# A routed-experts stage: expert words into registers ahead, the last octet's router in pieces, one meeting fewer per stage boundary

## What was changed

`sem` no longer adds an `all_engine_barrier` after clearing a stage's semaphores, except after the first attention; the next stage takes semaphores of other numbers than those just cleared. The words of group 0 are read into registers by TensorE in the last slots of the second attention, two per slot, those of group 1 after tiles 40, 44 and 48. The last octet's router is cut into pieces (`vector_newton` into `vector_aggr`, `vector_guess` and three `vector_root`, and so on, with the same operations in the same order), put beside tiles 2 to 34 where it stood beside tiles 3 to 20. Its scatters go one ahead of every second tile's store from tile 24 on, where all eight stood ahead of tile 16's.

```diff
+    def sem(self, ctx, reused=False):
+        sems, cleared = [], self.cleared
 
         def clear():
             self.nc.clear_and_free_semaphores(sems)
-            self.nc.all_engine_barrier()
+            if reused:
+                self.nc.all_engine_barrier()
+            self.cleared = [] if reused else [sem.num for sem in sems]
 
         def make(name):
-            sems.append(self.nc.alloc_semaphore(name=name))
+            num = [n for n in self.nc.free_semaphores if n not in cleared][0]
+            sems.append(self.nc.alloc_semaphore(name=name, num=num))
             return sems[-1]
...
+    def tensor_word(self, pe, g, w):
+
+        if w == 0:
+            pe.wait_ge(self.s["packed"], 3 * g + 3)
+        self.word[g, w] = pe.value_load(self.words[g][0:1, w:w + 1], min_val=0, max_val=2 ** 24 - 1)
...
-        sb, sem = c.sb(ctx), c.sem(ctx)
+        sb, sem = c.sb(ctx), c.sem(ctx, reused=True)
...
+                if o == OCTETS and j >= 2:
+                    for w in range(2 * (j - 2), min(2 * (j - 1), (R.groups[0].tiles + 7) // 8)):
+                        R.tensor_word(pe, 0, w)
...
+    SCATTERS = range(24, 24 + 2 * 2 * OP, 2)
...
-                if n == 16:
-                    for m in range(2 * OP):
-                        R.pool_scatter(pool, LAST, m)
+                if n in SCATTERS:
+                    R.pool_scatter(pool, LAST, SCATTERS.index(n))
                 store_tile(n)
...
-                    R.vector_newton(dve, LAST)
-                elif n == 5:
-                    R.vector_rows(dve, LAST)
-                elif n == 9:
+                if n == 2:
+                    R.vector_aggr(dve, LAST)
+                    R.vector_guess(dve, LAST)
+                elif n in (3, 4, 6):
+                    R.vector_root(dve, LAST, (3, 4, 6).index(n))
+                elif n in (7, 8):
+                    R.vector_rows(dve, LAST, range(2 * (n - 7), 2 * (n - 6)))
+                elif n == 12:
                     R.vector_logits(dve, LAST, ROUTE)
-                    R.vector_top(dve, LAST, 0)
-                elif n == 10:
-                    R.vector_top(dve, LAST, 1)
-                elif n == 11:
-                    R.vector_sums(dve, LAST)
+                    R.vector_max(dve, LAST, 0)
                 elif n == 14:
-                    R.vector_dest(dve, LAST, ROUTE)
+                    R.vector_taken(dve, LAST, 0)
+                elif n == 15:
+                    R.vector_max(dve, LAST, 1)
                 elif n == 16:
-                    R.vector_ends(dve, 1, ROUTE)
-                elif n == 17:
-                    R.vector_table(dve, 1)
-                elif n == 20:
+                    R.vector_taken(dve, LAST, 1)
+                elif n in (18, 19):
+                    R.vector_sums(dve, LAST, range(2 * (n - 18), 2 * (n - 17)))
+                elif n == 22:
+                    R.vector_picked(dve, LAST, ROUTE)
+                elif n == 23:
+                    R.vector_where(dve, LAST)
+                elif n == 24:
+                    R.vector_to(dve, LAST)
+                elif n == 26:
+                    R.vector_filled(dve, 1, ROUTE)
+                elif n == 27:
+                    R.vector_prefix(dve, 1, 0)
+                elif n == 28:
+                    R.vector_prefix(dve, 1, 1)
+                    R.vector_prefix(dve, 1, 2)
+                elif n == 30:
+                    R.vector_past(dve, 1)
+                elif n == 31:
+                    R.vector_line(dve, 1)
+                elif n == 34:
                     R.vector_words(dve, 1, ROUTE)
...
-                if n == 6:
+                if n == 9:
                     R.scalar_second(act, LAST)
-                elif n == 7:
+                elif n == 10:
                     R.scalar_turned(act, LAST, XT[:])
-                elif n == 12:
+                elif n == 18:
                     R.scalar_ratio(act, LAST)
...
-            word, expert = {}, {}
+            expert = {}
 
             def expert_of(n):
                 g, i = TILES[n]
-                if i == 0:
-                    pe.wait_ge(R.s["packed"], 3 * g + 3)
-                if i % 8 == 0:
-                    word[g] = pe.value_load(R.words[g][0:1, i // 8:i // 8 + 1], min_val=0, max_val=2 ** 24 - 1)
-                return (word[g] >> (3 * (i % 8))) & 7
...
-                if q > 2:
+                if q > 3:
                     pe.wait_ge(R.s["turned"], LAST + 1)
...
+                if n == 10:
+                    pe.wait_ge(s["x_lo"], 4)
                     R.tensor_turn(pe, LAST, XT)
-                elif n == 8:
+                elif n == 11:
                     R.tensor_logits(pe, LAST, ROUTE)
-                elif n == 13:
+                elif n == 21:
                     R.tensor_rank(pe, LAST, ROUTE)
-                elif n == 15:
+                elif n == 25:
                     R.tensor_count(pe, 1, ROUTE)
-                elif n == 19:
+                elif n == 32:
                     R.tensor_line(pe, 1, ROUTE)
+                elif n in (40, 44, 48):
+                    R.tensor_word(pe, 1, (n - 40) // 4)
```

More of the change, by code:

```diff
@@ L105, in __init__ @@
         self.stored = keep.enter_context(nc.semaphore("out_stored"))
+        self.cleared = []
     def sb(self, ctx):
@@ L119, in bank @@
         return ctx.enter_context(self.nc.psum_tensor(name, shape, F32))
-    def sem(self, ctx):
-        sems = []
+    def sem(self, ctx, reused=False):
+        sems, cleared = [], self.cleared
         def clear():
             self.nc.clear_and_free_semaphores(sems)
-            self.nc.all_engine_barrier()
+            if reused:
+                self.nc.all_engine_barrier()
+            self.cleared = [] if reused else [sem.num for sem in sems]
         def make(name):
-            sems.append(self.nc.alloc_semaphore(name=name))
+            num = [n for n in self.nc.free_semaphores if n not in cleared][0]
+            sems.append(self.nc.alloc_semaphore(name=name, num=num))
             return sems[-1]
@@ L204, in __init__ @@
         self.quads = Quads(self.groups)
+        self.word = {}
     def constants_pool(self, pool):
@@ L342, in group_of, with vector_aggr, vector_guess @@
         return 0 if r in GROUPS[0] else 1
+    def vector_aggr(self, dve, r):
+        c, s = self.c, self.s
+        for p in range(OP):
+            dve.bn_aggr(c.stats[:, OP * r + p, :], c.bn[:, OP * r + p, :]).then_inc(s["aggr"], 1)
     def vector_newton(self, dve, r):
+        self.vector_aggr(dve, r)
+        self.vector_guess(dve, r)
+        for turn in range(3):
+            self.vector_root(dve, r, turn)
+    def vector_guess(self, dve, r):
         c, s = self.c, self.s
         a, y, z = (self.newton[:, n, :] for n in range(3))
-        for p in range(OP):
-            dve.bn_aggr(c.stats[:, OP * r + p, :], c.bn[:, OP * r + p, :]).then_inc(s["aggr"], 1)
         n = 12 * r
@@ L358, in vector_newton, with vector_root, vector_rows @@
                           ).then_inc(s["newton"], 1)
[L359 to L368, removed]
+    def vector_root(self, dve, r, turn):
+        s = self.s
+        a, y, z = (self.newton[:, n, :] for n in range(3))
+        n = 12 * r + 3 + 3 * turn
+        dve.wait_ge(s["newton"], n)
+        dve.scalar_tensor_tensor(z, a, -0.5, y, ALU.mult, ALU.mult).then_inc(s["newton"], 1)
+        dve.wait_ge(s["newton"], n + 1)
+        dve.tensor_tensor(z, z, y, ALU.mult).then_inc(s["newton"], 1)
+        dve.wait_ge(s["newton"], n + 2)
+        dve.scalar_tensor_tensor(y, z, 1.5, y, ALU.add, ALU.mult).then_inc(s["newton"], 1)
+    def vector_rows(self, dve, r, tiles=range(OP)):
         c, s, rows, y = self.c, self.s, self.rows[r % RB], self.newton[:, 1, :]
-        dve.wait_ge(s["newton"], 12 * r + 12)
-        need(dve, self.scattered[r % RB], 16 * 2 * OP * (r // RB))
-        for p in range(OP):
+        if tiles[0] == 0:
+            dve.wait_ge(s["newton"], 12 * r + 12)
+            need(dve, self.scattered[r % RB], 16 * 2 * OP * (r // RB))
+        for p in tiles:
             t = OP * r + p
@@ L376, in vector_rows @@
                                      ALU.subtract, ALU.mult)
-        last.then_inc(s["x_hat"], 1)
+        if tiles[-1] == OP - 1:
+            last.then_inc(s["x_hat"], 1)
     def tensor_turn(self, pe, r, bank):
@@ L411, in vector_top, with vector_max @@
     def vector_top(self, dve, r, k):
+        self.vector_max(dve, r, k)
+        self.vector_taken(dve, r, k)
+    def vector_max(self, dve, r, k):
         s, logits, eq = self.s, self.logits, self.eq
@@ L421, in vector_top, with vector_taken @@
         dve.tensor_tensor(eq[:], eq[:], over(self.order[:], OP, 1), ALU.mult).then_inc(s["top"], 1)
+    def vector_taken(self, dve, r, k):
+        s, logits, eq = self.s, self.logits, self.eq
+        n = 11 * r + 6 * k
         dve.wait_ge(s["top"], n + 3)
@@ L434, in vector_top, with vector_sums, vector_either @@
                               ).then_inc(s["ratio"], 1)
```

(85 more changed lines are left out.)

## The computation

```python
x = x + tanh(g_xattn[0]) * L0_xattn(ctx, layernorm(x), mask)
x = x + tanh(g_ffn[0]) * L0_ffn(layernorm(x))
x = x + tanh(g_xattn[1]) * L1_xattn(ctx, layernorm(x))
x = x + tanh(g_ffn[1]) * L1_ffn(layernorm(x))
# L1_ffn
logits = xf @ router_w.T                        # 4096 tokens, 8 experts
top_w, top_i = top_k(softmax(logits), 2)
top_w = top_w / sum(top_w)
h = silu(einsum('nd,ehd->neh', xf, w_gate)) * einsum('nd,ehd->neh', xf, w_up)
y = einsum('neh,edh->ned', h, w_down)           # weighted by top_w and summed over the two
```

## Where the time went without the edit

| what | value |
| --- | --- |
| median of 3 runs | 1474.17 us |
| lowest, highest | 1471.81, 1474.20 us |
| the profiled execution's own time | 1472.28 us |
| its span | 1470.6 us |
| mean granted TensorE clock | 0.984 |
| PE busy | 1373.7 us (93%) |
| DVE busy | 952.0 us (65%) |
| ACT busy | 1014.6 us (69%) |
| POOL busy | 524.2 us (36%) |

### Profiler output for the unedited kernel

One profiled execution on the slowest core, in us unless ns is written; L12 is line 12 of the kernel. 1 busy time (PEld: TensorE's weight loads), 2 busy tenths in 40 slices (PEclk: granted clock), 3 DMA queues, 4 the chain that ended last, 5 costly groups with the idle time before them and its releaser, 6 DMA issues. The chain is left out here.

```text
span 1470.6 us, 33705 instructions
## 1 busy us (share of the span) xinstructions
PE 1373.7 (93%) x12029; PEld 1170.4 (80%) x12029; DVE 952.0 (65%) x2358; ACT 1014.6 (69%) x2019; POOL 524.2 (36%) x516
## 2 busy tenths in 40 slices
PE   5888699999999999999999999997999999979995
PEld 5787588888888888888888888876788888757874
DVE  6998766766766766667677666544355555557555
ACT  4887578677677676776776776655788888745552
POOL 4111454322322321423223222312334555554764
PEclk9999899999999999999999999999999999999998
DMA  7300799960000000000000000004000000013336
GB/s 219 96 1 1 152 171 95 64 72 2 2 2 2 2 2 2 2 2 2 2 2 2 2 2 2 1 1 131 1 30 9 16 16 16 22 44 79 92 103 186
DMA packets 124980, 60.46 MB, mean 41 GB/s; under 512 B 41945, under 2 KB 120241, under 8 KB 124690
## 3 DMA queue, kind: packets, MB, share of 16 engines
q1 hardware_dynamic: 120274, 48.92, 18.8%
q0 software_dynamic: 4544, 9.38, 1.9%
HBM read 28.84 MB, written 29.44 MB: 40 GB/s over the span
## 5 line engine op out<-in xcount | busy, mean ns | idle before, releaser
L1325 DVE SCALAR_TENSOR_TENSOR hidden<-psU,b_cols,gelu 128x512 f32<-128x512 f32 x256 | 191.4, 750 | 168.8 <-ACT gelu L1448 106.4
L1448 ACT ACTIVATE gelu<-psG,b_cols 128x512 f32<-128x512 f32 x256 | 176.5, 689 | 103.1 <-PE psG L142 91.2
L1274 POOL TENSOR_TENSOR combine_sum<-combine_sum,combineT 128x512 f32<-128x512 f32 x48 | 63.4, 1322 | 294.8 <-ACT combineT L1462 294.8
L1301 POOL TENSOR_TENSOR dispatchT<-dispatchT,dispatch_inv 128x512 f32<-128x512 f32 x64 | 67.8, 1059 | 232.6 <-DVE dispatch_inv L1427 232.6
L1582 PE MATMUL psU<-w_down,hidden 128*64 128x128 f32 x2048 | 123.4, 273 | 0.0
L1582 PE MATMUL psDown<-w_down,hidden 128*64 128x128 f32 x2048 | 122.7, 273 | 0.0
L1835 POOL TENSOR_TENSOR probs<-probs,row_sum 128x512 f32<-128x512 f32 x64 | 66.3, 1036 | 143.7 <-DVE row_sum L1948 143.4
L1582 PEld LDWEIGHTS psU<-w_down,hidden 128*64 128x64 f32 x2048 | 113.2, 137 | 1.3 <-issue 1.2
L1582 PEld LDWEIGHTS psDown<-w_down,hidden 128*64 128x64 f32 x2048 | 113.9, 137 | 0.1
L2012 ACT ACTIVATE probs<-psS,neg_max 128x128 f32<-128x128 f32 x256 | 91.4, 385 | 22.7 <-DVE neg_max L1945 22.4
L140 PE MATMUL psG<-slots_hi,w_gate_hi 128*128 128x512 f32 x256 | 106.0, 414 | 0.0
(11 more groups left out here) (400 smaller groups left out, 3614.4 us busy)
## 6 DMA issues: line engine op xcount, KB each, us to landing
sorted_x<-empty_rows SPq DMA_DIRECT2D x1, 12736.0 KB, 86.8
tile_rows<-sorted_x SPq DMA_DIRECT2D x78, 65.0 KB, 1.9
sorted_x<-empty_rows SPq DMA_DIRECT2D x1, 4544.0 KB, 31.8
expert_ys<-expert_y SPq DMA_DIRECT2D x16, 256.0 KB, 5.0
x<-in_x SPq DMA_DIRECT2D x8, 256.0 KB, 5.9
ctx<-in_ctx SPq DMA_DIRECT2D x8, 256.0 KB, 5.9
w_gate_raw<-in_L_ffn_Wg SPq DMA_DIRECT2D x1, 2048.0 KB, 10.5
w_up_raw<-in_L_ffn_Wu SPq DMA_DIRECT2D x1, 2048.0 KB, 15.7
```

The source lines that it names most:

```text
L1301: pool.tensor_tensor(e[:], e[:], over(rb[:], SEQ, 2), ALU.mult).then_inc(s["eb_normed"], 1)
L1325: dve.scalar_tensor_tensor(hid[e][:, half, :], U[half][:], bcol[:, 1, 4 * ch + 2 * e + half:][:, 0:1], gel[half][:], ALU.add, ALU.mult).th ...
L1448: act.activation(gel[half][:], G[half][:], ACT.Gelu, bias=bcol[:, 0, 4 * ch + 2 * e + half:][:, 0:1]).then_inc(s["gelu"], 1)
```

## Forecast, written ahead of the run

TensorE was taken to set the last stage's time, short of work where VectorE's chains route the last octet. Meetings 2.3, words 1 and router 2 us summed to 5.3 us off: 1468.9 us, range 1465.0 to 1472.5.

## On the chip

The edit hardly moved the run time (-0.3%).

The whole change took **1468.01 us** (median of 8 runs, 1466.18 to 1470.68) against 1473.80 us of before (8 runs, 1471.81 to 1475.43): a ratio of 0.997, 95% interval 0.9961 to 0.9979, that is 4.4 us by the ratio and 5.8 us by the medians. The prediction had 1468.9 us.

The account below looks back on a forecast made before the run.

Parts of the forecast that it names:

- Meetings: Two inner stage boundaries and the kernel's end lose their second all-engine meeting: about 2.3 us, counted in full at the last boundary.
- Words: Group 0's six later reads save some 0.3 us each, 1.8 us, less 0.8 us in the attention's last slots: net 1 us.
- the first word: Its read stands in a 2.62 us gap; taking it out only lengthens TensorE's wait for the second quad's rows: nothing.
- Router in pieces: Last octet's routing: the slice at 1338 lacks 1.3 us, its neighbours an estimated 1 us more; nearly all won, 2 us.
- The strongest way to slower: Seven loads stall TensorE in the attention's tail, scatters delay stores and group 1's rows: 8 us lost, 4 won, 1478 us.

## Afterwards

### Why the prediction came out right, and which step was wrong

The forecast was 5.3 us less and 1468.9 us; measured were 4.4 us by the ratio and 1468.01 us. That the sum fits is luck: of its three terms the meetings gave a little less than forecast, the words over twice as much, and the router's pieces, nearly half of the sum, nothing that can be measured. **The main cause: the missing second meetings and the word reads taken out of group 0's tiles. The two together, without the router's pieces, gave 0.9969 of before (0.9956 to 0.9981), the whole change 0.9970 (0.9961 to 0.9979).**

Starts of tiles (the first gate product of each) in the profiled executions, read from TensorE's timelines, in us from the first transposition of the last stage:

| kernel | tile 10 | tile 20 | tile 22 | tile 77 |
| --- | --- | --- | --- | --- |
| before | 22.46 | 41.94 | 45.22 | 134.41 |
| before, no exponential | 23.58 | 42.08 | 45.37 | 134.63 |
| meetings alone | 24.18 | 43.67 | 46.96 | 135.93 |
| words alone | 22.87 | 41.84 | 45.14 | 132.40 |
| meetings and words | 22.78 | 41.60 | 44.88 | 132.15 |
| whole change | 20.64 | 37.47 | 44.78 | 132.81 |
| router's pieces alone | 21.52 | 38.67 | 44.51 | 134.14 |
| whole, no exponential | 20.92 | 37.67 | 41.50 | 129.48 |

The kernels with no exponential leave it out of the last octet's weights, with a copy in its place, so that ScalarE loads no table there.

*Meetings, forecast 2.3 us (0.9 at each of two inner boundaries, 0.5 at the end).* The profiles show 0.7 us less idle time ahead of the second attention (3.1 to 2.4), 0.6 ahead of the last stage (2.4 to 1.8) and 0.55 at the end (from the start of VectorE's last two adds to the end of the span 5.43 us before, 4.88 after): 1.9 us. Alone they were timed at 1.0 us, with an interval from 0.3 slower to 2.4 us faster that holds this sum. The mechanism was right, the size a little high, because the 0.9 us was read from the wrong meeting: the one that starts at 156.1 us is that after the first attention, which the change keeps. Those taken out were shorter, as the one ahead of the last stage (line 128 of before from 1312 to 1316 us; count, ns, first to last start):

```profile
L128 SPq DRAIN  x1: 7/7/7, 1314.4 to 1314.4; - x1
...
L128 SPq EVENT_SEMAPHORE  x1: 17/17/17, 1315.0 to 1315.0; - x1
```

That is 0.65 us, and the one at 992.4 us took as long. At the end two were taken out and not one, of 0.5 us each.

*Words, forecast 1 us net: nothing for the first word, 0.3 us for each of six others, 0.8 us back in the attention's tail.* The six others were taken at the idle time that the rows show. The read costs 0.55 us, from 0.69 to 0.14 us between the starts of transpose and gate product, because without a read the product starts ahead of the end of the transpose before it, and with one it does not. From tile 10 to tile 77, where five of the six stood (at tiles 16 to 48), the kernel with the words alone is 2.4 us shorter than before (109.53 against 111.95), the kernel with meetings and words 2.4 us shorter than the one with the meetings alone (109.37 against 111.75). Group 1's three reads only moved, as forecast. In the attention's tail TensorE is now the last at the meeting by 0.3 us (its drain at 1315.3, VectorE's at 1315.0), but the stretch from the second attention's first product to the last stage's first did not grow: 319.09 us with meetings and words against 319.11 with the meetings alone, 322.12 with the words alone against 321.98 before. So next to none of the 0.8 us was given back, and the term is 2.4 us and not 1. Timed alone it was 1.5 us (0.3 to 2.8). Together with the meetings' 1.9 us that makes 4.3 us, and the two together were timed at 4.6 us.

That the first word brings nothing came true, but not for the reason given, a longer wait for the second quad's rows. With the words alone that wait stayed (0.83 us against 0.81), and the second quad's transposition came 6.31 us after the first one and no longer 7.20. What it gained was lost again, as the clock rose later in that execution (windows of before, then of the kernel with the words alone; the clock stands behind the five engines):

```profile
1322.50:1325.00 2.50, 2.50 (x15) 1.86 (x15) 1.16 (x3) 1.48 (x4) 1.89 (x3) 1.00 0.43 109
```

```profile
1322.50:1325.00 2.50, 2.50 (x9) 1.91 (x8) 1.25 (x3) 1.34 (x3) 1.89 (x3) 0.50 0.43 112
```

The later rise also came with the words where they were: the kernel before without the exponential, with the first word read in place, also has 0.50 there, and stands at 23.58 us at tile 10, 0.7 us behind the words alone. With the clock alike, the reads taken out of the start thus seem to be worth some 0.7 us; one profile of each does not show it.

*Router in pieces, forecast 2 us, "nearly all is won". This is the step that failed.* The stretch from 1338 to 1348 us lacked TensorE time (8.34 us busy of 10), and the prediction put that down to VectorE's chains alone. In the same stretch ScalarE loaded its tables for the exponential and back, 1.28 us each; without them the stretch is busy 8.87 us, so most of the lack was VectorE's. The pieces did fill the stretch: by tile 20 the whole change is 4.1 us ahead of meetings and words alone (37.47 against 41.60), more than forecast. At tiles 20 to 22 it loses nearly all of it (7.31 us for two tiles, 3.28 before), since the exponential now comes at tile 18, where the tiles run without slack. Without the exponential those two tiles take 3.83 us. Before, the loads cost 1.3 us as timed (0.9991, interval to 1.0001) and 0.9 us from tile 10 to tile 77 in the profiles; in the whole change 4.3 us as timed (0.9941 against 0.9970) and 3.3 us at the last tile. From tile 22 to tile 77 the kernels with words and pieces take a further 0.7 us (88.0 against 87.3 without the pieces), with the exponential or without; what causes that, no run shows. The last tile of the whole change starts at 132.81 us against 132.15 without the pieces: nothing won. A part of the loads' price is the clock: behind the stop, products take 0.63 us for 0.40. In the kernel with the pieces alone TensorE waits 1.85 us at the same place, but the products behind it take 0.39 us and its two tiles 5.84 us; in three profiles with the words ahead as well (the whole change, and it with a meeting put back at either place) the two tiles take 7.3 to 7.4 us. That fits the 1.6 us which the pieces gained alone (0.4 to 2.9) and did not gain beside the others, but a handful of profiles is no proof.

*The strongest way to slower*, reads that stall TensorE in the attention's tail and late scatters that hold back group 1's rows, did not show: no longer attention, and no wait of TensorE for group 1's rows.

What stays open: the parts alone gave 0.07, 0.10 and 0.11%, and meetings and words together 0.31%. The intervals, some 0.09% to either side, allow for plain addition of the first two (1.9 and 2.4 us by the profiles), but do not show it. In the profiles the meetings alone are 1.4 us behind meetings and words at tile 10 (24.18 against 22.78), having waited 2.47 us for the second quad's rows where the other waited 0.85; whether that wait belongs to the first word's read in place, one profile of each cannot tell. The clock of the second attention's start was a candidate. The first 20 us of that stage in before, in the kernel with meetings and words, and in the whole change (windows, the clock stands behind the five engines):

```profile
990.00:1010.00 20.00, 14.45 (x95) 13.04 (x94) 10.04 (x59) 8.16 (x14) 2.30 (x2) 0.83 0.73 195
```

```profile
990.00:1010.00 20.00, 14.93 (x114) 13.62 (x115) 10.81 (x61) 9.19 (x16) 4.19 (x4) 1.00 0.76 210
```

```profile
990.00:1010.00 20.00, 15.48 (x99) 14.64 (x100) 9.64 (x58) 8.12 (x14) 2.31 (x2) 0.83 0.83 227
```

From that stage's first product to the last stage's first it was 321.98, 319.09 and 323.94 us in these, a spread as large as the whole change's gain. A full clock there was seen in three of the five kernels that have the short gap ahead of it, and in none of the five with the long one; but with the second meeting put back ahead of the second attention the whole change took 1469.53 us (0.9976, 0.9968 to 0.9985), 0.9 us more and not 3, and the stretch took 321.20 us, less than the 323.94 us without it. So whether the shorter gap makes a full clock likelier is not settled.

### What to carry to other kernels

Before work is spread over a stretch that is short of its bounding engine, look at every engine of the stretch, not at the busiest: a table load on ScalarE that hides among other waits cost about three times as much once they were gone (0.9 to 3.3 us by the profiles; the timings, 1.3 to 4.3 us, have wide intervals). Read the length of what a change takes out at the place where it takes it out: the meeting that stayed took 0.9 us, those taken out 0.65. The price of a register read in TensorE's queue is the change of the distance between the products around it, not the idle time printed ahead of the next. And a sum that comes out right can hold wrong terms: only the parts, run one by one and in pairs, showed it.

### What the runs showed of the hardware

- The two ACT_TABLE_LOADs of 1.28 us around one exponential of 128x4 took ScalarE for 2.8 us and cost the kernel 4.3 us where TensorE ran without slack (3.3 by the profiles), 1.3 us where it did not (0.9 by the profiles). The Trainium skill, "ScalarE: Activation LUTs", section "What ACT_TABLE_LOAD costs", states about 1283 ns for the load, and the traces agree with 1.28 us; the drain of about 1380 ns that it adds to each switch is not seen here, where the load starts 0.01 us after the copy ahead of it has ended and the exponential 0.01 us or 0.02 us after its load, so the 1.28 us alone are counted.
- After an idle stretch of 1.75 us on TensorE its products took 0.63 us in place of 0.40; the granted clock of the ten microseconds from 1352 was 0.83, between its two levels of 2.4 and 1.2 GHz. After 1.85 us idle in the kernel with the router's pieces alone they stayed at 0.39 us.
- A meeting of all engines took 0.65 us from SyncE's drain to its release at the two inner boundaries (992.4 and 1314.4 us) and 0.9 us after the first attention; leaving it out took 0.7 and 0.6 us off TensorE's idle time.
- A read of a word into a register on TensorE cost 0.55 us between two products, of which 0.30 us is printed as idle time.
- The fourth load of the second quad's rows took 2.0 to 2.8 us from issue to landing in the six kernels with the words ahead, and 2.6 to 3.9 us in the four with the first word read in place, in one profile of each. Nothing here shows why.
